# Transposing a quantised FFN's operands by DMA instead of on the matmul engine, in a one-layer image block

## The chip, the cores and the metric

The kernel runs on one core of a Trainium2 chip. The core has five engines with a program each: TensorE (PE; its weight loads are shown as PEld), VectorE (DVE), ScalarE (ACT), GpSimd (POOL) and SyncE (SP), which here issues DMAs only. They meet by semaphores: an instruction waits until a semaphore has reached a value, and everything behind it on its engine waits with it. Sixteen DMA engines move data between the chip's memory and the on-chip SBUF, or within SBUF. TensorE writes into PSUM, eight banks of 512 fp32 columns. The metric is the device time of one execution in microseconds (us), the median of several runs.

## The reference

```python
# tokenizer: gray image, two 3x3 Scharr filters, half the sum of the absolute edges -> h [16, 256, 256]
...
# attention part: layer norm, then a long convolution along the tokens with a kernel K made of 64 modes
h = h + _L0_attn_ref(_layernorm(h, axis=-1), gamma, beta, LR, LI, CR, CI, D)
h = h + _L0_ffn_ref(_layernorm(h, axis=-1), w_gate, w_up, w_down)
...
def _weight_quant(w):                       # ternary: -1, 0 or 1, times one scale
    scale = 1.0 / jnp.clip(jnp.mean(jnp.abs(w)), 1e-05)
    wq = jnp.clip(jnp.round(w * scale), -1.0, 1.0) / scale
def _act_quant(x):                          # 8 bits, one scale a token
    scale = 127.0 / jnp.clip(jnp.max(jnp.abs(x), axis=-1, keepdims=True), 1e-05)
    xq = jnp.clip(jnp.round(x * scale), -128.0, 127.0) / scale
def _bitlinear(x, w):
    return jnp.einsum('bsi,oi->bso', _act_quant(x), _weight_quant(w))
gate = jax.nn.silu(_bitlinear(x, w_gate))   # w_gate, w_up [1024, 256]
up = _bitlinear(x, w_up)
return _bitlinear(gate * up, w_down)        # w_down [256, 1024]
```

There are 16 × 256 = 4096 tokens of 256 channels.

## The kernel before

Tokens lie on the 128 partitions, so `h` is 32 tiles of 128 tokens by 256 channels, kept in SBUF throughout. The program of each engine is written out by hand; the order in which a function is called inside an engine's block is the order of that engine.

**Convolution stage** (134 to 206 us of the profile). Sixteen groups `g` of 16 channels. For each, TensorE does `near(g)` (48 small matmuls with Toeplitz blocks that SP loads, L999), ScalarE copies the result reversed into SBUF (`evict`, L805), and TensorE does `natural(g)` one group later: a matmul for the far part (L1009) and four transposes of the evicted copy (L1013). VectorE then adds the group into `h` (`add_conv`, L1419). Six Toeplitz slots are reused; the load for group i waits until `near(i-6)` is done.

Into the same stage the preparation of the three FFN weights is woven. For each weight: ScalarE sums absolute values (`weight_sum`, L761), TensorE adds over partitions (`weight_total`, L930), VectorE scales and clips (`ternary`, L1153 to L1157), ScalarE writes the ternary values as 16-bit numbers (`ternary_end`, L809). TensorE then turns the 128 × 2048 values round with sixteen identity transposes into PSUM (`weight_transposed`, L937, called after groups 4, 9 and 13), and ScalarE copies them out (`weight_back`, L770 and L772). `weight_total` of the next weight waits for these copies, since it uses the same PSUM bank. After the last group TensorE sums the columns of the down weight (L1036).

**FFN stage** (from 218 us). The 32 tiles run in four rounds of eight (`GT`). For tile n: ScalarE quantises x (`x_quantize`, L835), TensorE transposes it (`x_transpose`, L1046), ScalarE copies it back (`x_back`, L843), TensorE multiplies with the gate and the up weight (`gate_up`, L1057; gate in banks 0 and 1, up in banks 2 and 3), ScalarE applies SiLU (L851), VectorE multiplies gate and up and takes the row maximum (`product`, L1505, L1509), once a pair of tiles makes the scales (L1516, L1519), and POOL quantises both products of the pair to fp16 integers (`quantize`, L657). TensorE transposes the quantised product in eight blocks (`p_transpose`, L1067), ScalarE copies that out of PSUM (`p_back`, L859), TensorE does the down product (L1077, L1079), ScalarE scales it (L867), POOL adds it to `h` (`add_down`, L670), and SP stores the tile (L446).

These steps overlap by a fixed lag. In step c TensorE does `p_transpose(c-4)`, `gate_up(c-1)`, `x_transpose(c)`, `down(c-4)`, where 4 is `LAG`; ScalarE does `y_scale(c-5)`, `p_back(c-4)`, `silu(c-1)`, `x_back(c)`, `x_quantize(c+1)`. `pq`, the quantised product, and `pT`, its transpose, have two slots each; `prod` has four. Once a round POOL also makes the deviations of the next round's tiles (L476, L479) and centres them (L624), and VectorE takes statistics and maxima for them (L1431, L1451) and the scales (L1460 to L1468), fitted in between.

Of the kernel before, what the change touches and what calls it, by code (L numbers as in the profile page):

```python
# [9 lines left out]
def build_vit_block(nc, x, scharr, gamma, beta, lam_re, lam_im, c_re, c_im, d_skip, w_gate, w_up, w_down, out):  # L10
# [9 lines left out]
    P = 128  # L20
# [33 lines left out]
    LAG = 4  # L54
# [13 lines left out]
    with ctx:  # L68
# [3 lines left out]
        def sem(name):  # L72
# [44 lines left out]
        pq = sb("pq", [P, 2, INNER], fp16)  # L117

        tern = (pq[:, :, :].rearrange("p a n -> p (a n)").bitcast(bf16),
                img[:, 2 * WN:5 * WN // 2].bitcast(bf16), img[:, 5 * WN // 2:3 * WN].bitcast(bf16))  # L120
        pT = mixed[:, 0:INNER].bitcast(fp16).rearrange("p (a o t) -> p a o t", a=2, o=IC)
# [9 lines left out]
        identb = sb("identb", [P, P], bf16)  # L131
# [88 lines left out]
        s_wT = sem("s_wT")  # L220
        s_wTs = sem("s_wTs")
# [76 lines left out]
        s_pT = sem("s_pT")  # L298
        s_pTs = sem("s_pTs")
# [63 lines left out]
        def _(sp):  # L363
# [86 lines left out]
        def _(pool):  # L450
            G = nc.gpsimd
            for m in (shift, identb, ident32, ident16):
                pool.memset(m[:, :, :] if m is shift else m[:, :], 0.0).then_inc(s_fill, 1)
            pool.wait_ge(s_fill, 4)
# [14 lines left out]
            for m in (identb, ident32, ident16):  # L469
# [15 lines left out]
            def rates():  # L485

                pool.wait_ge(s_lam, 64)
                pool.wait_ge(s_fill, 19)
# [68 lines left out]
            pool.wait_ge(s_fill, 20)  # L557
            for lo, hi_, at in ((0, 2 * B, 0), (P - 2 * B, P, QW + 1)):
                pool.memset(seam_x[lo:hi_, :, :, at:at + 1], 0.0).then_inc(s_fill, 1)
            pool.wait_ge(s_fill, 22)  # L560
# [130 lines left out]
        def _(act):  # L691
# [30 lines left out]
            def high_gray(u):  # L722
                act.wait_ge(s_gray, u + 1)
                if u == 0:
                    act.wait_ge(s_fill, 6)
# [38 lines left out]
            def weight_back(i):  # L764

                for k in range(KC):
                    act.wait_ge(s_wT, KC * i + k + 1)
                    src = bank[2 + k].bitcast(bf16)
                    if i < 2:
# [800 lines left out]
```

## Time and profile before

| what | value |
|---|---|
| median of three runs | 362.51 us (361.96 to 363.41) |
| the profiled execution | 363.52 us, its span 361.7 us |
| PE busy | 256.9 us, 71% |
| DVE busy | 259.4 us, 72% |
| ACT busy | 186.1 us, 51% |
| POOL busy | 199.9 us, 55% |
| chain that ended last | DVE 30%, POOL 25%, PE 16%, issue 15% |

No engine is busy for more than three quarters of the span. The share of busy time is an average over stages with different limits, so it doesn't say what a stage waits for; that is read from the waits and from the timeline of the stage. A timeline row gives the start, the duration, the engine, the line and operation, the tile written and the tiles read, shape and count (equal instructions in a row are merged into one), and in brackets how long the engine had waited and for whom.

### The profile page before, as it was taken

How to read it: one execution, taken by the hardware profiler on the slowest of the kernel's cores; microseconds unless marked ns; L12 is line 12 of the kernel's file. 1: busy time of each engine (PE TensorE's matmuls, PEld its weight loads, DVE VectorE, ACT ScalarE, POOL GpSimd, SP SyncE). 2: the span in 40 equal slices, each digit the busy share in tenths (PEclk: the TensorE clock that was granted, in tenths of full speed). 3: DMA queues.
4: the chain of work that ended last, by engine and by line, in shares of the span. 5: the costliest groups of instructions: out<-in, count | busy, mean ns of one | idle time of the engine just before them, and what ended most of it. 6: DMA issues, size and time to landing. Idle time of an engine off the chain costs nothing.

```text
span 361.7 us, 6183 instructions
## 1 busy us (share of the span) xinstructions
PE 256.9 (71%) x2129; PEld 155.2 (43%) x2144; DVE 259.4 (72%) x516; ACT 186.1 (51%) x298; POOL 199.9 (55%) x305
## 2 busy tenths in 40 slices
PE   0099776699940289369886824877967886889983
PEld 0044332244410058258665611453645554556652
DVE  4766999879689738946736375869959794977770
ACT  4315334087768601086332332565756774777862
POOL 3885222136435499907940025388489479656655
PEclk9999997599985679859988858698999998999999
DMA  5919537499439129809900000001001100100111
GB/s 184 249 40 354 152 105 231 135 219 220 117 66 281 60 62 212 168 3 223 213 4 0 2 0 0 1 2 43 20 28 37 52 29 15 44 29 30 44 44 60
DMA packets 40522, 34.15 MB, mean 94 GB/s; under 512 B 4906, under 2 KB 40106, under 8 KB 40492
## 3 DMA queue, kind: packets, MB, share of 16 engines
q1 hardware_dynamic: 40164, 33.78, 36.0%
q8 instruction: 14, 0.23, 0.3%
q14 instruction: 14, 0.11, 0.1%
q10 hardware_dynamic: 330, 0.03, 0.1%
HBM read 29.31 MB, written 4.49 MB: 93 GB/s over the span
## 4 chain that ended last, share of the span: by engine, by line
DVE 30%; POOL 25%; PE 16%; issue 15%; SPq 6%; ACT 5%; DMA 2%; POOLq 0%; ACTq 0%; DVEq 0%
POOL pq L657 9%; POOL h L670 6%; PE psum L999 5%; PE psum L909 4%; POOL img L624 4%; POOL fr L479 3%; DVE raw L1156 3%; SPq L381 3%; DVE st L1314 2%; PE psum L1009 2%; DVE gray_b L1297 2%; DVE gray_b L1300 2%; DVE h L1305 2%; SPq L371 1%; PE psum L937 1%
## 5 line engine op out<-in xcount | busy, mean ns | idle before, releaser
L909 PE MATMUL psum<-mixed,bparts 128*128 128x512 f16 x288 | 70.0, 406 | 20.4 <-POOL mixed L545 19.9
L1505 DVE TENSOR_TENSOR toe<-psum,raw 128x1024 f32<-128x1024 f32 x32 | 39.1, 1223 | 30.2 <-ACT raw L851 26.1
L657 POOL TENSOR_SCALAR pq<-toe,ptm 128x1024 f16<-128x1024 f32 x32 | 35.9, 1121 | 37.5 <-DVE ptm L1519 35.5
L909 PEld LDWEIGHTS psum<-mixed,bparts 128*128 128x128 f16 x288 | 29.0, 102 | 59.6 <-issue 26.7
L851 ACT ACTIVATE raw<-psum,gsc 128x1024 f32<-128x1024 f32 x32 | 35.6, 1113 | 13.1 <-PE psum L1057 13.1
L545 POOL TENSOR_TENSOR mixed<-gray_b,mixed 128x512 f16<-128x512 f32 x16 | 18.2, 1138 | 43.3 <-ACT mixed L728 43.3
L1509 DVE TENSOR_REDUCE ptm<-toe 128x1 f32<-128x1024 f32 x32 | 38.9, 1215 | 0.7
L1057 PE MATMUL psum<-wuT,mixed 128*128 128x512 bf16 x128 | 35.4, 402 | 0.5 <-DVE toe L1505 0.5
L1057 PE MATMUL psum<-wgT,mixed 128*128 128x512 bf16 x113 | 33.2, 415 | 3.1 <-ACT mixed L843 2.3
L1067 PE MATMUL psum<-ident,pq 128*128 128x128 f16 x256 | 20.5, 225 | 18.8 <-POOL pq L657 18.8
L1079 PE MATMUL psum<-wdT,mixed 128*128 128x256 f16 x256 | 33.2, 273 | 0.0
L1419 DVE SCALAR_TENSOR_TENSOR h<-psum,ksc,h 128x512 f32<-128x512 f32 x16 | 13.7, 868 | 26.8 <-PE psum L1013 26.7
L606 POOL TENSOR_TENSOR h<-h,bias 128x256 f32<-128x256 f32 x32 | 30.2, 1022 | 0.0
L624 POOL TENSOR_TENSOR img<-h,fmv 128x512 f32<-128x512 f32 x16 | 16.3, 1041 | 22.6 <-DVE fr L338 22.5
L859 ACT ACTIVATE mixed<-psum 128x512 f32<-128x512 f32 x32 | 19.1, 596 | 18.6 <-PE psum L1067 18.6
L805 ACT ACTIVATE mixed<-psum 128x512 f32<-128x512 f32 x16 | 11.1, 691 | 32.4 <-PE psum L999 32.3
L550 POOL TENSOR_TENSOR zlo<-z,zhi 128x512 f16<-128x512 f32 x15 | 17.4, 1157 | 17.8 <-ACT zhi L756 17.7
L999 PE MATMUL psum<-toe,zhi 128*32 128x128 f16 x448 | 26.8, 324 | 0.0
L1067 PEld LDWEIGHTS psum<-ident,pq 128*128 128x128 f16 x256 | 16.3, 100 | 23.6 <-POOL pq L657 18.0
L1079 PEld LDWEIGHTS psum<-wdT,mixed 128*128 128x128 f16 x256 | 25.0, 98 | 2.7
L999 PEld LDWEIGHTS psum<-toe,zhi 128*32 128x32 f16 x448 | 23.7, 233 | 3.8 <-issue 3.6
L835 ACT ACTIVATE mixed<-img,xsc 128x256 f16<-128x256 f32 (+1 forms) x32 | 16.2, 506 | 15.3 <-DVE xsc L1468 15.3
(227 smaller groups left out, 573.9 us busy)
## 6 DMA issues: line engine op xcount, KB each, us to landing
img<-in_x_dram SPq DMA_DIRECT2D x16, 768.0 KB, 6.3
toe<-filters SPq DMA_DIRECT2D x14, 512.0 KB, 6.0
out_dram<-h SPq DMA_DIRECT2D x32, 128.0 KB, 1.7
toe<-filters SPq DMA_DIRECT2D x14, 256.0 KB, 6.7
raw<-in_L_ffn_w_gate_dram SPq DMA_DIRECT2D x1, 1024.0 KB, 11.8
gray_b<-filters SPq DMA_DIRECT2D x2, 512.0 KB, 6.1
img<-in_L_ffn_w_up_dram SPq DMA_DIRECT2D x1, 1024.0 KB, 10.2
img<-in_L_ffn_w_down_dram SPq DMA_DIRECT2D x1, 1024.0 KB, 12.0
```

The source lines that it names most:

```text
L606: pool.tensor_tensor(h[:, t, ch], h[:, t, ch], bias[:, s:s + 1, ch].broadcast_to((P, B, CG)), op=ALU.add).then_inc(s_hb, 1)
L624: pool.tensor_tensor(cen_slots(r, i, 2), h[:, n:n + 2, :], mean, op=ALU.subtract).then_inc(s_cen0 if first else s_cen, 1)
L657: pool.tensor_scalar(pq[:, n % 2, :], prod[:, n % PR, :], ptm[:, 2, n % TR:n % TR + 1], HMAGIC, op0=ALU.mult, op1=ALU.add).then_inc(s_pq, 1)
L670: pool.tensor_tensor(h[:, n, :], h[:, n, :], ysb[:, n % 2, :], op=ALU.add).then_inc(s_out, 1)
L851: nc.scalar.activation(gate[:, c % 2].rearrange("p (j n) -> p j n", j=2), psum[:, 0:2, :], ACT.Silu, scale=gsc[:, 0, bass.ds(n, 1)]).then_ ...
L909: last = T.matmul(dst, bparts[:, bp, 3 * o + dx, :], gparts[:, u % PS, gp, :, dx:dx + H], start=(dx + i == 0), stop=(dx + i == 4))
L999: last = T.matmul(psum[32 * j:32 * j + NT, 4 + g % 2, P * q:P * q + P], z[:, 0:NT, g * CG + c], blocks[:, c // CR, :, c % CR, e], start=(k ...
L1057: last = T.matmul(bank[b0 + j], xT[:, c % 2, k, :], w[:, k, HI * j:HI * j + HI], start=(k == 0), stop=(k == KC - 1))
L1067: last = T.transpose(bank[5][:, 64 * o:64 * o + 64].bitcast(fp16), pq[:, c % 2, o * P:(o + 1) * P], ident16[:, :])
L1079: last = T.matmul(bank[6][:, 0:H], pT[:, c % 2, o, :], wdT[:, o, :], start=False, stop=(o == IC - 1))
L1505: V.tensor_tensor(prod[:, n % PR].rearrange("p (j n) -> p j n", j=2), psum[:, 2:4, :], gate[:, n % 2].rearrange("p (j n) -> p j n", j=2), ...
L1509: V.tensor_reduce(ptm[:, 0, n % TR:n % TR + 1], prod[:, n % PR, :], axis=AX.X, op=ALU.max, apply_absolute_value=True).then_inc(s_am, 1)
```

## The change

The eight identity transposes of each quantised product and the sixteen of each ternary weight are replaced by transposing DMAs that SP issues: 32 of 256 KB (128 × 1024 fp16) and three of 512 KB. They read SBUF and write SBUF, so `p_back` and `weight_back` on ScalarE go too. The weight tiles `wgT`, `wuT` and `wdT` are laid out as 16 blocks of 128 × 128. `pq` and `pT` get four slots each in the Toeplitz area, and the first ternary weight a tile of its own. The freed PSUM banks give the gate product a second pair (banks 4 and 5); the transposed x moves to bank 7. The lag becomes 5.

```diff
-    LAG = 4
+    LAG = 5
...
-        wgT = sb("wgT", [P, KC, INNER], bf16)
-        wuT = sb("wuT", [P, KC, INNER], bf16)
-        wdT = sb("wdT", [P, IC, H], fp16)
+        wT = (sb("wgT", [P, KC * IC, P], bf16), sb("wuT", [P, KC * IC, P], bf16), sb("wdT", [P, KC * IC, P], fp16))
...
-        pq = sb("pq", [P, 2, INNER], fp16)
...
+        QR = 4
+        pq = toe[:, PR * INNER:PR * INNER + QR * INNER // 2].bitcast(fp16).rearrange("p (a n) -> p a n", a=QR)
+        pT = toe[:, PR * INNER + QR * INNER // 2:PR * INNER + QR * INNER].bitcast(fp16).rearrange("p (a o t) -> p a o t", a=QR, o=IC)
+        tern0 = sb("tern0", [P, WN], bf16)
...
         @block.sync
...
+            def weight_transposed(i):
+                sp.wait_ge(s_tern, i + 1)
+                sp.dma_start_transpose(wT[i][:, :, :], tern[i]).then_inc(s_wT[i], 16)
+
             for i in range(TS, NG):
+                if i == TS + 5:
+                    weight_transposed(0)
                 load_toeplitz(i)
-
-            for n in range(NT):
+            for i in (1, 2):
+                weight_transposed(i)
+
+            def p_transpose(n):
+
+                sp.wait_ge(s_pq, n + 1)
+                if n >= QR:
+                    sp.wait_ge(s_y, n - QR + 1)
+                sp.dma_start_transpose(pT[:, n % QR], pq[:, n % QR, :]).then_inc(s_pT[n % QR], 16)
...
+            for n in range(NT):
+                p_transpose(n)
+                if n > LAG:
+                    store(n - LAG - 1)
+            for n in range(NT - LAG - 1, NT):
+                store(n)
...
             def quantize(n):
                 pool.wait_ge(s_psc, n // 2 + 1)
-                if n >= 2:
-                    pool.wait_ge(s_pT, n - 1)
-                pool.tensor_scalar(pq[:, n % 2, :], prod[:, n % PR, :], ptm[:, 2, n % TR:n % TR + 1], HMAGIC,
+                if n >= QR:
+                    pool.wait_ge(s_pT[n % QR], 16 * (n // QR))
+                pool.tensor_scalar(pq[:, n % QR, :], prod[:, n % PR, :], ptm[:, 2, n % TR:n % TR + 1], HMAGIC,
...
-                if g in (5, 10):
-                    weight_back((5, 10).index(g))
-            weight_back(2)
...
-                nc.scalar.activation(gate[:, c % 2].rearrange("p (j n) -> p j n", j=2), psum[:, 0:2, :], ACT.Silu,
+                nc.scalar.activation(gate[:, c % 2].rearrange("p (j n) -> p j n", j=2), psum[:, 4 * (c % 2):4 * (c % 2) + 2, :], ACT.Silu,
...
-                if from_start(r, c, LAG):
-                    p_back(r, c - LAG)
...
                 pe.wait_ge(s_wsum, i + 1)
-                if i:
-                    pe.wait_ge(s_wTs, KC * i)
-                T.matmul(bank[3][:, 0:1], ones[:, 0:P], wsum[:, i:i + 1], start=True, stop=True).then_inc(s_wtot, 1)
+                T.matmul(bank[3][:, i:i + 1], ones[:, 0:P], wsum[:, i:i + 1], start=True, stop=True).then_inc(s_wtot, 1)
...
-                if g in (4, 9, 13):
-                    weight_transposed((4, 9, 13).index(g))
             natural(NG - 1)
-            pe.wait_ge(s_wTs, 3 * KC)
+            for i in range(3):
+                pe.wait_ge(s_wT[i], 16)
...
-                for w, b0, freed, done in ((wgT, 0, s_silu, s_gate), (wuT, 2, s_prod, s_up)):
-                    if from_start(r, c, 1):
-                        pe.wait_ge(freed, n)
+                for w, b0, freed, done, slots in ((wgT, 4 * (c % 2), s_silu, s_gate, 2), (wuT, 2, s_prod, s_up, 1)):
+                    if from_start(r, c, slots):
+                        pe.wait_ge(freed, n + 1 - slots)
...
-                pe.wait_ge(s_pTs, n + 1)
+                pe.wait_ge(s_pT[c % QR], 16 * (GT // QR * r + c // QR + 1))
...
-                if from_start(r, c, LAG):
-                    p_transpose(r, c - LAG)
                 if from_start(r, c, 1) and (tiles_left or c == 0):
                     gate_up(r, c - 1)
```

Three places show how instructions move. The first is TensorE around the third weight, before: the end of group 13 (L999 are its last Toeplitz matmuls, L1009 and L1013 the second half of group 12), then the sixteen identity transposes, then group 14.

```order
L999 MATMUL psum<-toe,zhi 32x128 x4
L1009 MATMUL psum<-mixed,far_basis 128x16x16
L1013 MATMUL psum<-ident,mixed 128x128 x4
L937 MATMUL psum<-identb,img 128x128 x16
L999 MATMUL psum<-toe,zhi 32x128 x4
```

The same place after (the lines are now L987, L997 and L1001):

```order
L987 MATMUL psum<-toe,zhi 32x128 x4
L997 MATMUL psum<-mixed,far_basis 128x16x16
L1001 MATMUL psum<-ident,mixed 128x128 x4
L987 MATMUL psum<-toe,zhi 32x128 x4
L987 MATMUL psum<-toe,zlo 32x128 x4
```

Group 14 follows group 12's second half at once; the transposes have left TensorE.

The second is one FFN step of TensorE in the first round, before: transposes of the product, gate, up, transpose of x, down product.

```order
L1067 MATMUL psum<-ident,pq 128x128 x8
L1057 MATMUL psum<-wgT,mixed 128x512 x4
L1057 MATMUL psum<-wuT,mixed 128x512 x4
L1046 MATMUL psum<-ident,mixed 128x128 x2
L1077 MATMUL psum<-wd_sum,one 128x256
L1079 MATMUL psum<-wdT,mixed 128x256 x8
```

The same step after, where `pT` lies in the Toeplitz area and so is named `toe`:

```order
L1044 MATMUL psum<-wgT,mixed 128x512 x4
L1044 MATMUL psum<-wuT,mixed 128x512 x4
L1033 MATMUL psum<-ident,mixed 128x128 x2
L1055 MATMUL psum<-wd_sum,one 128x256
L1057 MATMUL psum<-wdT,toe 128x256 x8
```

The wait for the quantised product is no longer ahead of the gate product; a wait for the transposed product stands ahead of L1055.

The third is SP. Before, its last rows are the filter loads and the 32 stores:

```order
L415 DMA toe<-filters 64x8x256
L415 DMA toe<-filters 64x8x512
L415 DMA toe<-filters 64x8x256
L446 DMA out_dram<-h 128x256 x32
L68 UNCONDITIONAL_BRANCH
```

After, the end of the filter loads, the second and third weight, the first products, and then a transpose and a store in turn:

```order
L414 DMA toe<-filters 64x8x512
L414 DMA toe<-filters 64x8x256
L441 DMA_TRANSPOSE wuT<-img 128x16x128
L441 DMA_TRANSPOSE wdT<-img 128x16x128
L455 DMA_TRANSPOSE toe<-toe 128x8x128 x7
L460 DMA out_dram<-h 128x256
L455 DMA_TRANSPOSE toe<-toe 128x8x128
L460 DMA out_dram<-h 128x256
```

Each store now has a transpose ahead of it, and seven stores are left after the last one.

## Rows read from the trace of the kernel before

**Rows 1.** The page's head.

```profile
span 361.7 us, 6183 instructions
```

**Rows 2.** Busy time by stretch; columns: stretch, length, engines (instructions), granted clock, DMA.

```profile
190.00:215.00 25.00, 14.48 (x199) 11.77 (x199) 15.33 (x42) 8.64 (x13) 1.04 (x1) 0.74 0.00 1
```

**Rows 3.** Waits from 150 to 216 us; columns: total us, times, longest us.

```profile
PE psum L937 <- ACT pq L809: 9.3, 1, 9.3
```

**Rows 4.** Timeline of the steady FFN, TensorE and one ScalarE copy.

```profile
332.78 0.62 PE L1067 MATMUL psum<-ident,pq 128*128 128x128 f16 x8 [0.54 <-POOL pq L657]
...
333.24 1.03 PE L1057 MATMUL psum<-wgT,mixed 128*128 128x512 bf16 x4
...
335.19 1.04 PE L1079 MATMUL psum<-wdT,mixed 128*128 128x256 f16 x8
...
336.06 0.61 PE L1067 MATMUL psum<-ident,pq 128*128 128x128 f16 x8
...
339.65 0.62 PE L1067 MATMUL psum<-ident,pq 128*128 128x128 f16 x8 [0.16 <-POOL pq L657]
...
340.31 0.60 ACT L859 ACTIVATE mixed<-psum 128x512 f32<-128x512 f32 x1 [0.31 <-PE psum L1067]
```

**Rows 5.** Waits from 312 to 355 us.

```profile
POOL pq L657 <- DVE ptm L1519: 15.9, 6, 3.4
```

**Rows 6.** Chain that ended last: start, duration, piece; first quantisation of some pairs.

```profile
239.58 1.12 POOL pq L657
...
300.43 1.12 POOL pq L657
...
309.59 1.13 POOL pq L657
...
317.42 1.12 POOL pq L657
...
352.23 1.12 POOL pq L657
```

**Rows 7.** Timeline behind the first weight, ScalarE and TensorE.

```profile
159.01 2.02 ACT L805 ACTIVATE mixed<-psum 128x512 f32<-128x512 f32 x1
...
161.61 0.60 PE L1013 MATMUL psum<-ident,mixed 128*128 128x128 f32 x4
```

**Rows 8.** Timeline of TensorE at the second and third weight.

```profile
177.91 1.07 PE L937 MATMUL psum<-identb,img 128*128 128x128 bf16 x16 [1.37 <-ACT img L809]
...
183.42 0.35 PE L930 MATMUL psum<-wsum,ones 128*128 128x1 f32 x2 [1.57 <-ACT wuT L770]
...
196.29 1.89 PE L937 MATMUL psum<-identb,img 128*128 128x128 bf16 x16 [2.78 <-ACT img L809]
```

**Rows 9.** Timeline of ScalarE, the first quantised x.

```profile
213.26 0.51 ACT L835 ACTIVATE mixed<-img,xsc 128x256 f16<-128x256 f32 x1 [3.86 <-DVE xsc L1468]
```

**Rows 10.** DMA issues of the page: KB each, median us from issue to landing.

```profile
toe<-filters SPq DMA_DIRECT2D x14, 512.0 KB, 6.0
...
toe<-filters SPq DMA_DIRECT2D x14, 256.0 KB, 6.7
...
filters<-kpair SPq DMA_DIRECT2D x1, 256.0 KB, 2.1
```

**Rows 11.** Groups of VectorE instructions, 226 to 352 us: busy us, mean ns.

```profile
L1505 DVE TENSOR_TENSOR toe<-psum,raw 128x1024 f32<-128x1024 f32 x31 | 37.9, 1223 | 26.9 <-ACT raw L851 26.1 <-PE psum L1057 0.7
L1509 DVE TENSOR_REDUCE ptm<-toe 128x1 f32<-128x1024 f32 x31 | 37.7, 1215 | 0.7
L1431 DVE BATCH_NORM_STATS2 fst<-h 128x6 f32<-128x256 f32 x24 | 9.3, 415 | 0.0
```

**Rows 12.** DMA queues, 17.6 to 25.6 us: packets, MB, share of 16 engines.

```profile
q1 hardware_dynamic: 1103, 0.22, 14.6%
```

**Rows 13.** DMA queues, 2 to 6 us, the queue of ScalarE.

```profile
q10 hardware_dynamic: 84, 0.00, 1.0%
```

More of the change, by code:

```diff
@@ L81, in build_vit_block @@
         zlo = sb("zlo", [P, NT, H], fp16)
-        wgT = sb("wgT", [P, KC, INNER], bf16)
-        wuT = sb("wuT", [P, KC, INNER], bf16)
-        wdT = sb("wdT", [P, IC, H], fp16)
+        wT = (sb("wgT", [P, KC * IC, P], bf16), sb("wuT", [P, KC * IC, P], bf16), sb("wdT", [P, KC * IC, P], fp16))
+        wgT, wuT = (wT[i][:, :, :].rearrange("p (o k) n -> p k o n", k=KC) for i in range(2))
+        wdT = wT[2][:, :, :].rearrange("p (k o) t -> p o k t", k=KC)
         wd_sum = sb("wd_sum", [P, H], fp16)
@@ L219, in build_vit_block @@
         s_tern = sem("s_tern")
-        s_wT = sem("s_wT")
-        s_wTs = sem("s_wTs")
+        s_wT = [sem(f"s_wT{i}") for i in range(3)]
         s_ones = sem("s_ones")
@@ L297, in build_vit_block @@
         s_pq = sem("s_pq")
-        s_pT = sem("s_pT")
-        s_pTs = sem("s_pTs")
+        s_pT = [sem(f"s_pT{i}") for i in range(QR)]
         s_y = sem("s_y")
@@ L451, in _ @@
             G = nc.gpsimd
-            for m in (shift, identb, ident32, ident16):
+            for m in (shift, ident32, ident16):
                 pool.memset(m[:, :, :] if m is shift else m[:, :], 0.0).then_inc(s_fill, 1)
-            pool.wait_ge(s_fill, 4)
+            pool.wait_ge(s_fill, 3)
             for dy in range(3):
@@ L468, in _ @@
             pool.memset(E[:, 1, :, 0:1], 0.0).then_inc(s_fill, 1)
-            for m in (identb, ident32, ident16):
+            for m in (ident32, ident16):
                 pool.affine_select(out=m[:, :], in_=m[:, :], compare_op=ALU.not_equal, fill=1.0, base=0,
@@ L762, in weight_sum @@
                                      accum_out=wsum[:, i:i + 1]).then_inc(s_wsum, 1)
[L764 to L769, printed above, removed]
-                        nc.scalar.activation((wgT, wuT)[i][:, k, :], src, ACT.Copy).then_inc(s_wTs, 1)
-                    else:
-                        nc.scalar.activation(wdT[:, :, k * P:(k + 1) * P], src.rearrange("p (o n) -> p o n", n=P),
-                                             ACT.Copy).then_inc(s_wTs, 1)
             load_lam()
-            act.wait_ge(s_fill, 7)
+            act.wait_ge(s_fill, 6)
             nc.scalar.activation(spare[:, :], ones[:, 0:1], ACT.Sin)
@@ L927, in weight_total @@
                 pe.wait_ge(s_wsum, i + 1)
-                if i:
-                    pe.wait_ge(s_wTs, KC * i)
-                T.matmul(bank[3][:, 0:1], ones[:, 0:P], wsum[:, i:i + 1], start=True, stop=True).then_inc(s_wtot, 1)
-            def weight_transposed(i):
-                pe.wait_ge(s_tern, i + 1)
-                for k in range(KC):
-                    for o in range(IC):
-                        at = o * H + k * P if i < 2 else k * INNER + o * P
-                        last = T.transpose(bank[2 + k][:, 64 * o:64 * o + 64].bitcast(bf16), tern[i][:, at:at + P], identb[:, :])
-                    last.then_inc(s_wT, 1)
+                T.matmul(bank[3][:, i:i + 1], ones[:, 0:P], wsum[:, i:i + 1], start=True, stop=True).then_inc(s_wtot, 1)
             def filter_products():
@@ L1045, in x_transpose @@
                 for k in range(KC):
-                    last = T.transpose(bank[4][:, 64 * k:64 * k + 64].bitcast(fp16), xq[:, c % 2, k * P:(k + 1) * P], ident16[:, :])
+                    last = T.transpose(bank[7][:, 64 * k:64 * k + 64].bitcast(fp16), xq[:, c % 2, k * P:(k + 1) * P], ident16[:, :])
                 last.then_inc(s_xT, 1)
@@ L1078, in down @@
                 for o in range(IC):
-                    last = T.matmul(bank[6][:, 0:H], pT[:, c % 2, o, :], wdT[:, o, :], start=False, stop=(o == IC - 1))
+                    last = T.matmul(bank[6][:, 0:H], pT[:, c % QR, o, :], wdT[:, o, :], start=False, stop=(o == IC - 1))
                 last.then_inc(s_y, 1)
             def step(r, c, tiles_left=True):
-                if from_start(r, c, LAG):
-                    p_transpose(r, c - LAG)
                 if from_start(r, c, 1) and (tiles_left or c == 0):
@@ L1152, in ternary @@
                 c = slice(i, i + 1)
-                link(V.tensor_scalar(wmean[:, c], bank[3][:, 0:1], 1.0 / (INNER * H), CLIP, ALU.mult, ALU.max))
+                link(V.tensor_scalar(wmean[:, c], bank[3][:, c], 1.0 / (INNER * H), CLIP, ALU.mult, ALU.max))
                 link(V.reciprocal(winv[:, c], wmean[:, c]))
```

39 lines of the change are left out of this document (12 added, 27 removed).

## The prediction

> **What bounds the kernel now.** I read the page's head first: the span is 361.7 us [rows 1]; the profiled execution took 363.52 us, so 1.8 us lie around the span, and it stands 1.0 us above the median of the three runs, 362.51. Then the busy times by stretch, for the two stages that the change touches: the convolution (134 to 206 us of the span) and the quantised FFN (from 218 us to the end). Then, in each, who waits for whom, and the timeline at that place.
>
> In the convolution TensorE is the engine that the others follow, and it is not full: 14.48 of 25 us at 190 to 215 us [rows 2]. The waits say why: 9.3 us in one piece before the first weight's identity transposes (L937), until ScalarE has written the ternary weight [rows 3]. TensorE takes its instructions in order, so the convolution groups behind L937 wait too.
>
> In the FFN no engine is full; a ring sets the pace. In the steady part the eight transposes of a quantised product (L1067) start at 332.78 and the gate product behind them at 333.24; SiLU, the gate-times-up product, its maximum and POOL's quantisation of that pair follow one another, and the pair's own transposes start at 339.65 [rows 4]: 6.87 us for two tiles, all of it dependency. POOL waits 15.9 us in six pieces there, 2.65 each [rows 5], and the five pairs from 317.42 to 352.23 take 34.81 us, 6.96 each [rows 6]. TensorE is the next limit: from one tile's transposes to the next tile's, 332.78 to 336.06, is 3.28 us with no wait in it [rows 4]. Six of the fifteen pair distances are of another kind: those that also carry a round's deviations or centring, such as 300.43 to 309.59, 9.16 us [rows 6]. There POOL's pieces follow each other in the chain without a wait, so POOL itself is the limit.
>
> **Part 1: the weights' transposes leave TensorE and ScalarE.** Four places, each by what TensorE is spared. First weight: the 9.3 us look like the prize, but the second half of convolution group 4 needs ScalarE's copy L805, which stands in its queue behind the ternary copy and the next weight's sum; it runs from 159.01 to 161.03, and the transposes that need it (L1013) start at 161.61 [rows 7]. TensorE can only do group 5's first half earlier, in time that it now idles. Gain 0.6 us. Second weight: 1.37 us of wait and 1.07 of transposes at 177.91 [rows 8]; what stands behind it (group 10) has its inputs: 2.4. The third weight's sum at 183.42 waits 1.57 us for ScalarE's unpacking copies [rows 8], which go: 1.6. Third weight: a wait of 2.78 and 1.89 of transposes at 196.29 [rows 8]; group 14 needs neither: 4.7. The ternary arithmetic on VectorE stays, but it follows the same groups and so moves with them. Sum 9.3. The granted clock over 190 to 215 us is 0.74 [rows 2]; at full clock TensorE's 14.48 busy us there would be up to 3.8 shorter, and shorter pauses may keep some of it. The trace doesn't show which pause matters; I take 0.7 of it, bounds 0 and 2. **−10.0 us.**
>
> What takes their place: three transposing DMAs of 512 KB from SP. The first stands ahead of the filter load for group 11 and waits for the first ternary weight; that load already waits for group 5's first half, which today comes after the same ternary weight, so it does not get later. The third can start when its ternary weight is written, at 196.2 today, less the 4.6 us of the first three places: 191.6. Its first reader is the column sum of the down weight, and TensorE has nothing else to do before the first quantised x, which ScalarE starts at 213.26 [rows 9], 10.0 us earlier after the change. That leaves 11.7 us. A 512 KB load lands after 6.0 us and a 256 KB one in smaller pieces after 6.7 [rows 10]: it costs nothing, and without that cover its excess over 11.7.
>
> **Part 2: the product's transposes leave TensorE, the copy leaves ScalarE, the gate has two bank pairs.** TensorE's time for a tile falls to 336.06 − 333.24 = 2.82 us [rows 4]. The ring is cut: the gate product no longer stands behind POOL's quantisation. The floors of an ordinary pair are then 5.64 us for TensorE, and for VectorE two products and two maxima, 2 × (1.22 + 1.22) [rows 11], with 0.4 us of scales 5.3; with four of the next round's statistics, 4 × 0.42 [rows 11], up to 6.9. The last five pairs, without statistics: 34.8 − 5 × 5.7 = 6.3 us. Three ordinary pairs of the rounds before (309.59 to 317.42 is one, 7.83 us [rows 6]): 0.9 each by VectorE's 6.9, 2.7. The six POOL-bound distances, and one before them that waits for the start of a round, I leave as they are. **−9.0 us.**
>
> **Part 3: what a transposing DMA costs.** No row shows one. Its latency D: a 256 KB DMA landed after 2.1 us (the filter taps out of SBUF) and after 6.7 us (filters into 64 partitions) [rows 10]. I take 4.0, nearer to the first, which also reads all partitions of SBUF. D enters twice. At the end nothing covers it: from the quantised product, 339.65, to the end of the copy L859, 340.91, the old way takes 1.3 us [rows 4], so 4.0 − 1.3 = **+2.7**. And a longer ring closes: the down product of tile n (1.04 at 335.19), then from the gate of tile n+5 to the quantised tile n+4 (333.24 to 339.65, 6.41) [rows 4], the DMA, and the down product of tile n+4. With 0.1 of semaphores that is 7.55 + D = 11.55 us for four tiles, 2.9 a tile against TensorE's 2.82: **+0.5** over the ordinary pairs.
>
> Its rate, since one queue takes the products one after the other: 256 KB are 1024 runs of 256 bytes over 16 engines. The seam loads' packets, some 200 bytes, took 14.6% of 16 engines over 8 us for 1103 of them, 17 ns each [rows 12]: 1.1 us a product. If the data moves in pieces of 32 bytes, 8192 of them, the nearest rows are ScalarE's packets of four bytes, 1.0% of 16 engines over 4 us for 84, 7.6 ns each [rows 13], so 3.9 us, or again the 17 ns, 8.7 us. I take a rate under 2.8, since 256 bytes is the run at both ends; 3.9 and 8.7 stay as bounds.
>
> SP's other work: each store now stands behind a transpose that waits for POOL's quantisation. The store of tile n−6 needs the addition of that tile, which POOL has done before it quantises tile n, so no store is late; the last seven follow the last transpose, and only the very last of them sets the end.
>
> Sum: −10.0 − 9.0 + 2.7 + 0.5 = −15.8 us: 347.7 on the profiled execution, **346.7 us** on the median.
>
> **The rivals.** *The FFN gives nothing back.* VectorE, POOL, or the chain of statistics, centring and scales at each round's start keeps every pair at its length. For it: POOL is the limit in six of fifteen distances already. Against it: in the last six POOL waits 2.65 us each [rows 5]. 362.5 − 10.0 + 2.7 = 355.2.
>
> *The DMA is slower than I take it, yet hidden in part.* At D = 6.7 the four-tile ring is 14.25 us, 3.6 a tile; the 9.0 go, and the end costs 5.4: 357.9. At 3.9 us a product the queue sets the FFN's pace. Today fourteen pairs, from 239.58 to 352.23, take 8.05 us each [rows 6], 4.02 a tile; thirty tiles at 3.9 save 3.6 us: 362.5 − 7.3 − 3.6 = 351.6. So 351 to 361.
>
> *Slower than before: the transposing queue is the bound.* By the same sum the time is today's at 30 × (rate − 4.02) = 7.3, a rate of 4.3 us; above it every tenth of a us costs 3. Midway between 3.9 and 8.7, at 6.3, it gives 423.6; at 8.7, 496. For it: 32-byte pieces at the seam loads' 17 ns. Against it: no row shows 256 KB holding 16 engines for 4 us.
>
> The Trainium skill has a rule on this side ("VectorE: DVE Perf Modes", "The three transpose paths"): a 128×128 transpose takes 390 ns on TensorE and 1309 ns by DMA, and TensorE is the choice where PSUM will do as a destination. The trace does not bear out its TensorE figure for a run of eight, 0.62 us in all [rows 4]; no row tests its DMA figure. If that held for eight blocks in a row, 10.5 us a product by estimate, this rival would give some 550 us.
>
> *It doesn't do what it says* in the convolution: a weight transpose later than its 11.7 us holds TensorE at the column sum. It would take most of the 10 us and leave the FFN's 5.8: 356.7.
>
> **How the numbers follow.** Forecast 0.56 (340.5 to 351); FFN gives nothing 0.11; DMA slow but partly hidden 0.12; a late weight 0.02; the queue as the bound 0.19, of which 0.02 within half a per cent of today. The low end: 9.3 and 2.0 of clock, 9.0 and 2.4 if VectorE's statistics fall into gaps, D at 2.1 (+0.8): 362.5 − 21.9, or 340.5. The range 340.5 to 361 leaves out most of the last case and little else, so it holds 0.8. Half a per cent, 1.8 us, is about what a measurement of this kernel can tell from no change. Faster 0.56 + 0.11 + 0.11 + 0.02 = 0.80; same 0.03, from the edges of the slow cases; slower 0.17.
>
> **What would show it.** Convolution: the last addition of the convolution ends some 10 us earlier; no wait of TensorE for a ternary copy is left, but one for L805 stays near 157 to 161 us. FFN: POOL's quantisations of ordinary pairs 5.7 us apart at the end, long ones still about 9. DMA: landing near 4 us after issue, no wait of the down product for it. It is wrong if the down product waits for the DMA in every tile, if the transposes of one pair land over 2.8 us apart, or if the steady pair stays at 6.9.

## The result and the profile after

| | before | after |
|---|---|---|
| median | 362.24 us (361.30 to 363.41, 4 runs) | 348.86 us (347.15 to 350.11, 4 runs) |
| ratio, 95% interval | | 0.9626 (0.9565 to 0.9687) |
| the profiled execution, its span | 363.52 us, 361.7 | 347.15 us, 345.4 |

The kernel got 13.4 us faster, where 15.8 were forecast (346.7, with a range of 340.5 to 361). The profiled execution of after is the fastest of its four and stands 1.7 us under their median, that of before 1.3 over its own. So the two traces lie 16.3 us apart, the medians 13.4.

The page of after: span, busy time of the engines (share of the span, instructions), and the DMA packets.

```profile
span 345.4 us, 5561 instructions
...
PE 241.3 (70%) x1840; PEld 136.3 (39%) x1840; DVE 264.7 (77%) x516; ACT 161.0 (47%) x260; POOL 205.9 (60%) x303
...
DMA packets 80550, 44.07 MB, mean 128 GB/s; under 512 B 44937, under 2 KB 80137, under 8 KB 80523
```

TensorE lost 15.6 us of busy time, ScalarE 25.1. The packets grew by 40,028, from 40,522. If the DMA moves its data in rows of 256 bytes, 32 products make 32 x 1024 packets and three weights 3 x 2048, which is 38,912 of them.

The chain that ended last, first quantisation of some pairs; the pairs are those of [rows 6].

```profile
232.14 1.12 POOL toe L678
...
289.19 1.12 POOL toe L678
...
297.76 1.12 POOL toe L678
...
304.11 1.12 POOL toe L678
...
332.59 1.12 POOL toe L678
```

From the second pair to the last it is now 100.45 us, before 112.65. The long distance in the middle is still 8.57 (297.76 less 289.19; it was 9.16), the ordinary one behind it 6.35 (7.83), and the last five take 28.48 (34.81).

The steady FFN, POOL, SP and TensorE, which answers [rows 4] (start, duration, engine, line, tiles, and in brackets the wait before it):

```profile
321.31 2.33 POOL L678 TENSOR_SCALAR toe<-toe,ptm 128x1024 f16<-128x1024 f32 x2 [1.05 <-DVE ptm L1495]
...
321.71 1.03 PE L1044 MATMUL psum<-wgT,mixed 128*128 128x512 bf16 x4
...
322.45 1.23 SPq L455 DMA_TRANSPOSE toe<-toe  x1
...
323.74 0.57 SPq L460 DMA_DIRECT2D out_dram<-h  x1
...
324.53 1.03 PE L1044 MATMUL psum<-wgT,mixed 128*128 128x512 bf16 x4
...
326.95 2.33 POOL L678 TENSOR_SCALAR toe<-toe,ptm 128x1024 f16<-128x1024 f32 x2 [1.19 <-DVE ptm L1495]
```

A tile takes TensorE 2.82 us, from gate product to gate product (321.71 to 324.53), and no wait stands ahead of a product there. A pair takes 5.64 (321.31 to 326.95): TensorE sets the pace now. POOL still waits, but 1.1 us a pair in place of 2.65 [rows 5]. SP is occupied for 1.23 us by each transpose's issue and 0.57 by each store's.

DMA issues of after, median us from issue to landing:

```profile
toe<-toe SPq DMA_TRANSPOSE x32, 3.1
...
wgT<-tern SPq DMA_TRANSPOSE x1, 4.4
wuT<-img SPq DMA_TRANSPOSE x1, 6.5
wdT<-img SPq DMA_TRANSPOSE x1, 4.3
```

So D, the latency that the prediction took as 4.0, is 3.1. The weights land well inside their 11.7 us.

The convolution stage is measured from VectorE's first addition into `h` to its last; the first and the last of them before, and then after:

```profile
136.66 1.36 DVE L1419 SCALAR_TENSOR_TENSOR h<-psum,ksc,h 128x512 f32<-128x512 f32 x1
...
205.07 1.62 DVE L1419 SCALAR_TENSOR_TENSOR h<-psum,ksc,h 128x512 f32<-128x512 f32 x2 [2.18 <-PE psum L1013]
```

```profile
135.23 0.75 DVE L1395 SCALAR_TENSOR_TENSOR h<-psum,ksc,h 128x512 f32<-128x512 f32 x1
...
197.66 1.62 DVE L1395 SCALAR_TENSOR_TENSOR h<-psum,ksc,h 128x512 f32<-128x512 f32 x2 [2.17 <-PE psum L1001]
```

The ledger by marks of the two traces, in us of the span:

| stretch | before | after | difference | forecast |
|---|---|---|---|---|
| to the first addition of the convolution | 136.66 | 135.23 | −1.4 | 0 |
| from there to the end of its last addition | 70.04 | 64.06 | −6.0 | −10.0 |
| from there to the first quantisation | 23.7 | 23.7 | 0 | 0 |
| quantisations, first to last | 124.1 | 111.9 | −12.2 | −8.5 |
| from the end of the last one to the end | 7.17 | 10.43 | +3.3 | +2.7 |
| sum | 361.7 | 345.4 | −16.3 | −15.8 |

The first line can't be put down to the change: before that point it only spares POOL the making of one identity tile, and over all twelve traces of this document the mark lies anywhere from 135.2 to 138.7, with and without that tile. Three of the others are off, and the experiments go at them.

### The profile page after: what moved, and what is told of

It reads as the page before. It is cut to its first block, busy times and chain, and to the rows that moved or that the text cites. A ratio compares the mean times of both kernels' runs of the same rounds, so it can differ in the third digit from the quotient of the medians.

```text
span 345.4 us, 5561 instructions
## 1 busy us (share of the span) xinstructions
PE 241.3 (70%) x1840; PEld 136.3 (39%) x1840; DVE 264.7 (77%) x516; ACT 161.0 (47%) x260; POOL 205.9 (60%) x303
## 4 chain that ended last, share of the span: by engine, by line
DVE 31%; POOL 25%; PE 16%; issue 14%; SPq 7%; ACT 4%; DMA 2%; POOLq 0%; ACTq 0%; DVEq 0%
POOL toe L678 10%; POOL h L691 6%; PE psum L987 4%; PE psum L907 4%; POOL fr L500 4%; POOL img L645 3%; DVE raw L1132 3%; SPq L380 3%; DVE st L1290 2%; PE psum L1001 2%; DVE gray_b L1273 2%; DVE img L1132 2%; DVE gray_b L1276 2%; DVE h L1281 2%; PE psum L997 2%
## 5 line engine op out<-in xcount | busy, mean ns | idle before, releaser
L907 PE MATMUL psum<-mixed,bparts 128*128 128x512 f16 x288 | 67.1, 394 | 20.2 <-POOL mixed L566 19.6
L678 POOL TENSOR_SCALAR toe<-toe,ptm 128x1024 f16<-128x1024 f32 x32 | 35.9, 1120 | 26.0 <-DVE ptm L1495 23.9
L858 ACT ACTIVATE raw<-psum,gsc 128x1024 f32<-128x1024 f32 x32 | 35.6, 1112 | 12.2 <-PE psum L1044 12.2
L1044 PE MATMUL psum<-wgT,mixed 128*128 128x512 bf16 x128 | 37.0, 416 | 2.9 <-ACT mixed L850 2.8
L1057 PE MATMUL psum<-wdT,toe 128*128 128x256 f16 x256 | 36.6, 291 | 0.0
L627 POOL TENSOR_TENSOR h<-h,bias 128x256 f32<-128x256 f32 x32 | 33.5, 1102 | 0.0
L867 ACT ACTIVATE mixed<-psum,ysc 128x256 f32<-128x256 f32 x32 | 15.1, 473 | 28.2 <-POOL h L691 18.5
L1057 PEld LDWEIGHTS psum<-wdT,toe 128*128 128x128 f16 x256 | 26.6, 104 | 4.2
L987 PE MATMUL psum<-toe,zhi 128*32 128x128 f16 x448 | 26.8, 324 | 0.0
L1395 DVE SCALAR_TENSOR_TENSOR h<-psum,ksc,h 128x512 f32<-128x512 f32 x16 | 14.6, 920 | 15.1 <-PE psum L1001 14.2
L691 POOL TENSOR_TENSOR h<-h,mixed 128x256 f32<-128x256 f32 x32 | 22.7, 726 | 4.0 <-ACT mixed L867 4.0
L987 PEld LDWEIGHTS psum<-toe,zhi 128*32 128x32 f16 x448 | 23.6, 232 | 3.8 <-issue 3.8
L1044 PEld LDWEIGHTS psum<-wuT,mixed 128*128 128x128 bf16 x128 | 11.8, 103 | 32.0 <-DVE toe L1481 21.0
L645 POOL TENSOR_TENSOR img<-h,fmv 128x512 f32<-128x512 f32 x16 | 16.3, 1040 | 12.5 <-DVE fr L337 12.5
L987 PE MATMUL psum<-toe,zlo 128*32 128x128 f16 x224 | 22.2, 321 | 0.0
```

Of the source, the lines that this page charges most:

```text
L627: pool.tensor_tensor(h[:, t, ch], h[:, t, ch], bias[:, s:s + 1, ch].broadcast_to((P, B, CG)), op=ALU.add).then_inc(s_hb, 1)
L645: pool.tensor_tensor(cen_slots(r, i, 2), h[:, n:n + 2, :], mean, op=ALU.subtract).then_inc(s_cen0 if first else s_cen, 1)
L678: pool.tensor_scalar(pq[:, n % QR, :], prod[:, n % PR, :], ptm[:, 2, n % TR:n % TR + 1], HMAGIC, op0=ALU.mult, op1=ALU.add).then_inc(s_pq, 1)
L691: pool.tensor_tensor(h[:, n, :], h[:, n, :], ysb[:, n % 2, :], op=ALU.add).then_inc(s_out, 1)
L858: nc.scalar.activation(gate[:, c % 2].rearrange("p (j n) -> p j n", j=2), psum[:, 4 * (c % 2):4 * (c % 2) + 2, :], ACT.Silu, scale=gsc[:, ...
L907: last = T.matmul(dst, bparts[:, bp, 3 * o + dx, :], gparts[:, u % PS, gp, :, dx:dx + H], start=(dx + i == 0), stop=(dx + i == 4))
```

## The experiments

Each run stands beside runs of the kernel before, 362.57 us (360.51 to 363.48) in the first four, 362.24 (360.98 to 365.42) in the next four, 362.11 (355.69 to 364.52) in the last two. For the last two no ratio is given: one of those runs of before, 355.69, lies 5.8 us under the next.

**Each half of the change alone.** First the kernel before with only the weights by DMA.

```diff
-        wgT = sb("wgT", [P, KC, INNER], bf16)
...
+        wT = (sb("wgT", [P, KC * IC, P], bf16), sb("wuT", [P, KC * IC, P], bf16), sb("wdT", [P, KC * IC, P], fp16))
...
+                if i == TS + 5:
+                    weight_transposed(0)
                 load_toeplitz(i)
+            for i in (1, 2):
+                weight_transposed(i)
...
-                if g in (4, 9, 13):
-                    weight_transposed((4, 9, 13).index(g))
```

> The kernel before with the three weights transposed by DMA, the product still by TensorE, lag 4, one gate bank pair. Theory (two separate gains, one in the convolution and one in the FFN): the convolution alone gains what it gained in the changed kernel, 6.0 us between its first and last addition, and the FFN's steady pair stays at 6.9 us: 356. Rival (the gain is all in the convolution, and the FFN only starts earlier): 349.

Measured: 359.44 us (359.10 to 361.58), ratio 0.9915 (0.9885 to 0.9945). Then the kernel after with the weights back on TensorE and ScalarE (the edit above, backwards):

> The changed kernel with the weights back on TensorE and ScalarE (identity transposes, unpacking copies and their waits as before). Theory: the FFN gains its 12.2 us between first and last quantisation and gives back 3.3 at the end, the convolution gains nothing: 353, the steady pair at 5.6 us. With e1 the two gains should add up to that of the whole change within 2 us. Rival: 356 or more, if the FFN's gain needs the earlier start.

Measured: 353.26 us (352.79 to 355.54), ratio 0.9769 (0.9723 to 0.9815). The halves give 3.1 and 9.3 us, 12.4 of the 13.4: they add up. The second run came out as forecast. The first did not: its convolution stage is 7.1 us shorter in its trace (62.9 in place of 70.0), about as in after, but the stretch behind its last quantisation, which this edit leaves as it was, grew by 2.5 (9.6 in place of 7.2). TensorE's clock was granted at half in it, and in the kernel before at full. In the two lines, first the weights alone and then before, the clock is the third number from the end (stretch, length, busy time of PE, PEld, DVE, ACT and POOL, granted clock, DMA share, GB/s):

```profile
350.00:359.80 9.80, 5.05 (x26) 3.33 (x26) 0.00 (x0) 2.09 (x4) 3.45 (x7) 0.50 0.16 54
```

```profile
352.00:361.00 9.00, 3.53 (x36) 2.57 (x34) 0.13 (x1) 2.50 (x5) 5.53 (x8) 1.00 0.19 60
```

TensorE's waits there are nearly the same in both: 0.69, 1.25, 0.69 and 0.69 us, before 0.69, 1.25, 0.69 and 0.81. The forecast of ten for the convolution is wrong in both kernels.

**The second gate pair.** The kernel after with one pair of banks for the gate (ScalarE's SiLU reads it there).

```diff
-                for w, b0, freed, done, slots in ((wgT, 4 * (c % 2), s_silu, s_gate, 2), (wuT, 2, s_prod, s_up, 1)):
+                for w, b0, freed, done, slots in ((wgT, 0, s_silu, s_gate, 1), (wuT, 2, s_prod, s_up, 1)):
```

> The changed kernel with the gate product in one bank pair again. Theory (the ring is cut by taking the transposes out of TensorE's queue, not by the second gate pair): SiLU ends some 2.05 us after the gate product starts, sooner than the next gate product 2.82 us after it, so the pair stays at 5.6 to 5.8 us and the time at 349 to 350. Rival (the second pair makes the gain): steady pair 6.3 us or more, 354.

Measured: 347.88 us (344.17 to 351.29), ratio 0.9549 (0.9476 to 0.9621), pairs of 5.64 us. The doubled gate bank brings nothing that these runs show.

**The latency.** The kernel after with the lag of before.

```diff
-    LAG = 5
+    LAG = 4
```

> The changed kernel with lag 4 instead of 5. Theory (the DMA's 3.1 us are hidden only because the down product comes a step later): the ring is down 1.04 + one tile 2.82 + 6.41 + 3.1 = 13.4 us for four tiles, so the steady pair is 6.7 us instead of 5.6 and TensorE waits for the DMA at the down product in every pair; eight pairs at +1.0, less 1 at the end: 355. Rival (3.1 us are short enough anyway): 348.

Measured: 360.13 us (357.81 to 362.36), ratio 0.9939 (0.9900 to 0.9979). The steady pairs alternate between 6.06 and 7.23, mean 6.65, as forecast; the time was missed by 5, because ordinary pairs of the earlier rounds grew too, up to 9.53, where I had counted the steady ones. Its waits from 226 us on (total, times, longest):

```profile
PE psum L1055 <- DMA toe<-toe: 30.2, 15, 4.1
```

In after, over 226 to 345 us, that row is 1.5 us, once. The weight load ahead of the product waits for the DMA six times, three in long pairs and three at the end of the kernel, none in the steady part; the product itself waits mostly for ScalarE:

```profile
PEld psum L1055 <- DMA toe<-toe: 11.5, 6, 2.9
...
PE psum L1055 <- ACT mixed L867: 9.5, 6, 2.7
```

One step of lag decides: with four steps TensorE stands 30.2 us before down products until the DMA has landed, and nearly all that the product's transposes give is gone (360.13 against 359.44 for the weights alone).

No run gives the kernel before a lag of five with its identity transposes. Its TensorE needs 3.28 us a tile without a wait [rows 4], 6.56 a pair; by this estimate the lag alone could have brought its steady pair from 6.96 to 6.56 at best, not to 5.70.

**The rate.** The kernel after with a second, and then a third, transpose of every product into spare memory that nobody reads. The edit of the first:

```diff
+                for d in range(1):
+                    m = 1 * n + d
+                    if m >= 2:
+                        sp.wait_ge(s_extra[m % 2], 16 * (m // 2))
+                    sp.dma_start_transpose(extra[:, m % 2], pq[:, n % QR, :]).then_inc(s_extra[m % 2], 16)
                 sp.dma_start_transpose(pT[:, n % QR], pq[:, n % QR, :]).then_inc(s_pT[n % QR], 16)
```

> The changed kernel with each product transposed twice, first into a spare tile that nobody reads, then as it should be (extra work, so its time is a price, not a version). In the changed kernel's trace 13197 packets took 65.5% of 16 engines over 31 us, 24.6 ns each, so a product of 1024 packets holds the engines 1.6 us. Theory (the queue has a rate, and the products share it): 3.1 us for two and 0.35 for the store, 3.5 a tile, so the steady pair goes from 5.64 to 7.0 us, TensorE waits for the DMA in every pair, and the time is 359. Rival (the 3.1 us to landing are latency, and transposes overlap, so only SP's issue counts: 1.23 + 1.23 + 0.57 us a tile): pair 6.1, 352.

> The same with two extra transposes for each product. Theory (rate): 3 x 1.57 + 0.35 = 5.1 us a tile, a pair 10.1 us, longer than every pair of the kernel before, so slower than the kernel before: 385. Rival (latency only): SP issues 3 x 1.23 + 0.57 = 4.3 us a tile, pair 8.5: 366.

Measured: 357.09 us (356.42 to 357.89), ratio 0.9839 (0.9769 to 0.9910), steady pairs of 6.3 to 6.7; and 385.18 us (384.18 to 386.00), ratio 1.0597 (1.0522 to 1.0673), pairs of 8.5 to 10.1. The first lies between theory and rival. The second has the theory's time, but by another sum: its last five pairs are 9.35 us in the mean, not 10.1, and the stretch behind the last quantisation grew to 20.6. SP in the first of the two, steady FFN:

```profile
317.60 1.23 SPq L463 DMA_TRANSPOSE tern<-toe  x1
318.87 1.34 SPq L464 DMA_TRANSPOSE toe<-toe  x1
320.95 1.23 SPq L463 DMA_TRANSPOSE tern<-toe  x1
```

and in the second:

```profile
320.36 2.61 SPq L463 DMA_TRANSPOSE tern<-toe  x2
...
325.09 2.61 SPq L463 DMA_TRANSPOSE tern<-toe  x2
```

SP issues one behind the other, and the store behind them, without a pause: 3.35 us a tile with two transposes (317.60 to 320.95), 4.73 with three (320.36 to 325.09). Once the queue is the bound, one more transpose costs 1.38 us. The queue's share of 16 engines from 300 to 331 us, in the two kernels:

```profile
q1 hardware_dynamic: 19748, 5.67, 92.0%
```

```profile
q1 hardware_dynamic: 21577, 6.02, 96.5%
```

So the engines are full at nearly the same point, and these runs don't tell which of the two, SP's issuing or the DMA engines, would be the limit without the other. In after, over the same 31 us, the share is 65.5%, and SP's 1.23 + 0.57 fit into TensorE's 2.82.

**The third ternary weight.** The forecast for the convolution took VectorE's ternary arithmetic to move with its groups at no cost. VectorE and POOL in after, at the third weight:

```profile
181.12 2.06 DVE L1395 SCALAR_TENSOR_TENSOR h<-psum,ksc,h 128x512 f32<-128x512 f32 x1 [0.95 <-PE psum L1001]
...
183.68 6.09 DVE L1132 TENSOR_SCALAR img<-img,winv 128x2048 f32<-128x2048 f32 x1
189.81 1.23 DVE L1133 TENSOR_SCALAR img<-img 128x2048 f32<-128x2048 f32 x1
190.95 1.40 DVE L1395 SCALAR_TENSOR_TENSOR h<-psum,ksc,h 128x512 f32<-128x512 f32 x2
```

```profile
182.87 5.81 POOL L627 TENSOR_TENSOR h<-h,bias 128x256 f32<-128x256 f32 x4
```

and in before, where POOL's last four bias additions had ended when it came:

```profile
187.74 2.06 DVE L1419 SCALAR_TENSOR_TENSOR h<-psum,ksc,h 128x512 f32<-128x512 f32 x1 [5.04 <-PE psum L1013]
...
190.29 2.73 DVE L1156 TENSOR_SCALAR img<-img,winv 128x2048 f32<-128x2048 f32 x1
193.06 1.23 DVE L1157 TENSOR_SCALAR img<-img 128x2048 f32<-128x2048 f32 x1
194.20 1.40 DVE L1419 SCALAR_TENSOR_TENSOR h<-psum,ksc,h 128x512 f32<-128x512 f32 x2
```

```profile
183.23 2.83 POOL L606 TENSOR_TENSOR h<-h,bias 128x256 f32<-128x256 f32 x4
```

The two ternary instructions take 7.32 us in place of 3.96. They end after POOL, and the additions of groups 11 and 12 wait behind them; TensorE then waits for those, up to 6.6 us in one piece. In the experiment the pair is called behind group 12 and the 16-bit copy behind group 14, when POOL is all but through.

```diff
-                if g in (3, 8, 12):
-                    ternary_end((3, 8, 12).index(g))
+                if g in (3, 8, 14):
+                    ternary_end((3, 8, 14).index(g))
...
-                if g in (2, 7, 11):
-                    ternary((2, 7, 11).index(g))
+                if g in (2, 7, 13):
+                    ternary((2, 7, 13).index(g))
```

> The changed kernel with the third weight's ternary arithmetic on VectorE two groups later (group 13 instead of 11) and its last step on ScalarE after group 14 instead of 12. Theory (the convolution gained 6.0 us and not 10.0 because the earlier start put this arithmetic, 6.09 us instead of 2.73, beside POOL's additions of the bias, which run until 188.7): behind them it takes 2.8 us or less, and the last addition of the convolution comes 3.4 us earlier: 345. Rival (it only waits elsewhere, since the down weight's transpose then lands some 6 us later and TensorE sums its columns first): 349 to 351.

Measured: 344.89 us (344.58 to 345.38), ratio 0.9499 (0.9432 to 0.9565), 4.0 us better than after and faster than both kernels. Its VectorE at that place:

```profile
188.08 1.43 DVE L1132 TENSOR_SCALAR img<-img,winv 128x2048 f32<-128x2048 f32 x1
189.54 2.71 DVE L1133 TENSOR_SCALAR img<-img 128x2048 f32<-128x2048 f32 x1
192.19 1.38 DVE L1395 SCALAR_TENSOR_TENSOR h<-psum,ksc,h 128x512 f32<-128x512 f32 x2
```

4.14 us for the two. From group 10's addition to the start of the last one the trace of after has 17.4 us, this one 14.5: 2.9 us are the edit's. That isn't scatter: the three traces with the late ternary have 14.5 to 14.6 there, the seven others with the weights by DMA 16.6 to 18.7. The wait that the rival named is there too, 3.48 us of TensorE for the third weight's DMA, but ScalarE starts its first quantised x 6.5 us after the last addition as in after, so it costs nothing. The stage as a whole is 5.1 shorter (59.0 against 64.1); the other 2.2 lie before the edited place, where this execution had more of the full clock (0.83 over 150 to 170 us, after 0.74).

**The end of the kernel.** From the last quantisation on, after:

```profile
333.73 1.23 SPq L455 DMA_TRANSPOSE toe<-toe  x1
...
336.47 0.47 ACT L867 ACTIVATE mixed<-psum,ysc 128x256 f32<-128x256 f32 x1 [3.36 <-POOL h L691]
...
337.09 0.37 PE L1055 MATMUL psum<-wd_sum,one 128*128 128x256 f16 x1 [2.69 <-ACT mixed L867]
...
337.26 1.91 PE L1057 MATMUL psum<-wdT,toe 128*128 128x256 f16 x8
...
339.99 1.91 PE L1057 MATMUL psum<-wdT,toe 128*128 128x256 f16 x8
```

Two things besides the DMA stand here. The down product of tile 30 waits for ScalarE, whose two output slots POOL frees late, behind its quantisations. And the last two down products take 1.91 us each, not 1.04: the granted clock is half from 335.8 us on, in the wait of 2.69. First four output slots in place of two (the slots' numbers and waits follow, and ScalarE's second round is written out for them):

```diff
-        ysb = mixed[:, INNER:INNER + 2 * H].rearrange("p (a n) -> p a n", a=2)
+        ysb = mixed[:, 0:4 * H].rearrange("p (a n) -> p a n", a=4)
...
```

> The changed kernel with four slots instead of two for the scaled down product, in the space that the transposed product has left. Theory (at the end the down product of tile 30 waits at 337.1 for the slot that POOL frees only after the last pair's quantisation, not for its DMA, and TensorE then runs at half clock): the wait goes, the last two down products move up by 2 us, and some of the waits of ScalarE for POOL in the long pairs (18.5 us in all) with them: 346. Rival (the last transposes, landing 3.1 us after 335.7, are as late as that slot): 348 to 349.

Measured: 348.18 us (347.23 to 350.39), ratio 0.9594 (0.9515 to 0.9672), as the rival said. The same product there:

```profile
338.50 0.40 PE L1056 MATMUL psum<-wd_sum,one 128*128 128x256 f16 x1 [2.50 <-DMA toe<-toe]
338.69 1.91 PE L1058 MATMUL psum<-wdT,toe 128*128 128x256 f16 x8
```

The wait changes its releaser and stays: slot and DMA come free at about the same time. Then, with the third ternary late, spare products for TensorE in the pauses of the drain, the steps behind the last tile that no new tile follows.

```diff
             for c in range(LAG):
                 step(NT // GT, c, False)
+                for _ in range((3, 2, 6, 2, 0)[c]):
+                    T.matmul(bank[7][:, 0:512], xT[:, 1, 0, :], wgT[:, 0, 0:IC // 2], start=True, stop=True)
```

> The third ternary late, as in the run before it, and TensorE is given 3, 2, 6 and 2 spare 128x512 products, whose result nobody reads, behind the down products of tiles 27 to 30, in gaps in which it now waits 1.23, 0.66, 2.00 and 0.66 us. Each takes about 0.21 us at full clock, so all of them end before the next down product is due. In the run without them the clock was granted at half from 331.5 us to the end, and the down products of tiles 30 and 31 took 1.91 us in place of 1.04. Theory that the pauses bring the half clock down on the drain: it stays at full clock, both products take 1.04, and the tail from the end of the last quantisation to the end of the span goes from 10.2 to about 8.5 us; the time about 343.3. Rival, that the spare products change nothing: they take twice as long themselves at half clock, 10.2 us or a little more stay, 345.

> The same with 5, 4, 8 and 3 spare products, 1.07, 0.86, 1.7 and 0.64 us. Where the smaller number does not hold the full clock and this does, the pauses' length decides; the second gap's 0.86 us then stands 0.2 beyond the wait that it fills, so at full clock about 343.5, and at half clock, where the spare products take 0.43 each, up to 2 us later than without them, 347.

Measured: 344.83 us (343.24 to 346.87) and 345.94 us (341.19 to 348.53). The drain of the first, and its clock (stretch, length, busy time of the five engines, granted clock, DMA):

```profile
335.91 1.03 PE L1057 MATMUL psum<-wdT,toe 128*128 128x256 f16 x8
...
337.71 1.03 PE L1057 MATMUL psum<-wdT,toe 128*128 128x256 f16 x8
```

```profile
330.00:342.00 12.00, 6.73 (x46) 4.21 (x46) 1.13 (x3) 1.92 (x5) 6.36 (x10) 0.97 0.64 163
```

The stretch from the last quantisation to the end is 8.6 us in both, 10.4 without the spare products: with the pauses filled the clock stays, as the theory has it. In the median nothing of it is to be seen (344.89 without them), because the half clock elsewhere scatters by as much: over 150 to 170 us it was 0.74 in the profiled run of the first, 0.83 in the one without spare products. The larger numbers are no better than the smaller.

## Why the prediction was right, and where it was not

**The forecast case came.** The four rivals are out: the FFN did give (steady pairs 5.64), D was under 4, the queue is at two thirds, and no weight was late. The sum is near for a reason that is partly luck: the convolution gave 4 us less than its term, the FFN 3.7 more. (The terms of the low end add up to 340.6, not 340.5.)

**Convolution, −10.0, measured −6.0.** The places came as named. Up to group 10's addition the forecast was 0.6 + 2.4 + 1.6 = 4.6, and the traces give 5.2 (51.08 us after the first addition, now 45.89). The wait for L805 stayed, as said: TensorE's waits from 134 to 206 us have

```profile
PE psum L1001 <- ACT mixed L815: 4.2, 3, 2.4
```

and no wait for a ternary copy. The step that failed is "so moves with them": by groups 11 and 12 only 1.8 of the 5.2 were left. The ternary arithmetic moved earlier onto POOL's bias additions, and 3.4 us went there. Behind it the third weight's place gave 4.2 (4.7 was the term), which ends at 6.0. The late ternary weight shows it: without that collision 2.9 come back. The 6.0 of these two traces is no outlier: with the weights on TensorE the stage takes 70.0 and 68.7 us in two traces, with the weights by DMA and the ternary arithmetic in its old place 62.7 to 65.7 in seven. The term for the clock can't be told from them: over the end of the stage the granted clock is 0.88 (185 to 199 us) where it was 0.76 (185 to 206), but the scatter between executions is as large.

**FFN, −9.0, measured −12.2.** The steady pairs are right to 0.1: 34.81 to 28.48 us, 6.33, by TensorE's 2.82 a tile. The three ordinary pairs of earlier rounds were mis-sized: taken at 6.9 for VectorE with all its statistics, they came to 6.34, 5.83 and 6.35, so 4.9 in place of 2.7. The engine was the right one, and it has hardly a gap left there, as the first two show (stretch, length, VectorE's busy time, granted clock, DMA share, GB/s):

```profile
267.66:274.00 6.34, 6.20 (x16) 1.00 0.60 105
274.00:279.83 5.83, 5.80 (x10) 1.00 0.67 155
```

Its term was too large. Only the second of these stretches holds four statistics (L1407), and they add 1.38 us, not 4 × 0.42, since the rows of neighbouring instructions overlap; the first and the third hold maxima and scales of the next round in their place. The low end of the range had allowed 2.4 for this. The seven long pairs gave 1.0 where nothing was counted.

**Ring and latency, +0.5, measured 0.** With D at 3.1 the four-tile ring is 10.65 us, 2.66 a tile, under TensorE's 2.82. That the ring is real the shorter lag shows: there the DMA is waited for in one tile of each pair. The sign "no wait of the down product for it" held in the steady part; one down product, in a long pair, waited 1.5 us for it.

**The end, +2.7, measured +3.3.** The size is near, the cause only half: 1.9 us of it are the half clock, which the spare products take away; what is left, 1.4, is about what D adds over the 1.3 of the old way (1.8 by its measured 3.1). The prediction had no term for the clock at the end. That the new, longer waits cost it isn't shown: the weights alone keep the old end of the kernel with nearly its old waits, and the clock fell to half there as well, 9.6 us. At half clock on both sides the change costs 0.8 us at the end, at full clock on both sides 1.4.

**The rate.** "Under 2.8" was right: 1.38 us is what one more transpose costs when its queue is full, near the 1.1 of the seam loads' packets. The rival of a slower queue needed 4.3. The figure in the Trainium skill ("VectorE: DVE Perf Modes", "The three transpose paths"), 1309 ns for a 128 x 128 block by DMA, can't be multiplied by eight for eight blocks in one DMA, as the prediction's 550 us did: all eight land in 3.1 us.

## What to carry to other kernels

A stage that gets faster is moved against what runs beside it: before counting a gain, lay the shifted instructions over the other engines' rows, for VectorE above all over POOL's. Where a DMA takes over work between two engines, its latency has to be paid with lag (here one step was worth some 11 us; the four slots were not tested apart), and the price is left where nothing follows, at the end. At the end of a kernel, where pauses of TensorE are many, look at the granted clock in both traces before a difference in time is put down to the change: here the clock made 1.9 us of 3.3.

## What the runs showed of the hardware

- A transposing DMA of 128 x 1024 16-bit values within SBUF lands 3.1 us after its issue, and still 3.2 with three times as many of them; in a queue issued without pause each one more takes 1.38 us, 190 GB/s (256 KB by 1.38 us). SP is held 1.23 us for each as a rule, 1.34 in the full queue. The Trainium skill ("Advanced Engine Details and Errata", "X-Bar Transpose (TRN2)") expects 350 to 400 GB/s; the fullest queue here, three transposes a tile, moved 6.02 MB in 31 us, 194 GB/s, at 96.5% of 16 engines.
- Two VectorE instructions on 128 x 2048 fp32 took 4.0 to 4.1 us with POOL idle, or all but idle, and 7.3 beside four POOL additions. The first of them ended 1.1 us after the last of these. The Trainium skill ("SBUF — State Buffer", "Who interferes with whom") says that the two engines share a pair of ports, and that, with VectorE in a mode that uses both pairs, the one that comes second is blocked for the whole of the other's instruction. The end just behind POOL's agrees with that; but the last of POOL's four began at 186.5 us, after VectorE's at 183.68, so VectorE was held for more than the one instruction that came before it. Why POOL's four took 5.81 us there and 2.83 in the kernel before stays open: with the ternary arithmetic moved away from them they still took 5.69.
- TensorE's granted clock fell to half (0.50 over 336 to 345 us) at the end of after, in the last of waits of 1.23, 0.66 and 2.69 us between down products, and stayed at full (0.97 over 330 to 342 us) with spare work in them. With waits of 0.69, 1.25 and 0.69 us it fell in one trace (the weights alone) and stayed at full in another (before); what decided between these two stays open.
